# Loads of the output stage moved into the scan's block, and two pairs of scan products merged, in a float32 early-fusion kernel

## The chip, the cores and the metric

The kernel runs on one core of a Trainium2 chip. The metric is the time of one execution on the device in microseconds (us), as a median of several runs; lower is better. All arithmetic is float32.

## The reference, cut to what matters

Sixteen image patches and 128 text tokens give 144 time steps of a 256-wide feature for each of 64 batch rows. A recurrent cell runs over the 144 steps, one after the other, with a state of 4 blocks of 32 x 32 per batch row; its output goes through `W_out` and is added to `h`. A mixture of experts, gated by the mean over time, follows.

```python
def step(S, inp):
    logits_t, k_t, v_t, beta_t, q_t = inp
    ...
    uw = mask * softmax(logits_t); uw = uw / (uw.sum(-1) + 1e-8)   # top 2 of 4 blocks
    retrieved = einsum('bnij,bnj->bni', S, kn)
    delta = v_t - retrieved
    outer = delta[..., :, None] * kn[..., None, :]
    S_upd = tanh(beta_t[..., None] * S + outer)
    S_new = (1 - w) * S + w * S_upd
    Sq = einsum('bnij,bj->bni', S_new, q_t)
    block_out = Sq * (Sq * sigmoid(Sq))
    out_t = einsum('bn,bnd->bd', softmax(logits_t), block_out)
...
h = h + attn(layernorm(h))
h = h + ffn(layernorm(h))
```

## The kernel before, in words

The work runs in blocks, one behind the other; at the end of a block all engines wait for each other, and SP (SyncE, which issues nearly all transfers) waits for its last transfers. The blocks: embedding, projection and routing inputs in 18 groups of 8 time steps (NG = 18, T = 144); the router; the **scan**; the **output stage** in the same 18 groups; the gate; the experts; the sum and the stores.

The scan. A state `S` of 128 x 2048 per partition holds 16 slots, and each step works on it in two halves X = 0 and 1, so there are 288 half steps. For one half of one step:

- TensorE forms the outer products of `delta` and the keys on top of the decayed state (`outer`, L871), then the retrieval for the other half, which needs that half's new state (`retrieve`, L842), then it opens the next accumulations (`open_arg`, L859, twice; `seed_value`, L849; `spread_beta`, L855).
- ScalarE takes the tanh of the two quarters of the half, first a = 1 (L805), then a = 0 (L807), and copies GpSimd's decayed quarter into PSUM (L801).
- VectorE multiplies each tanh by its routing weight (`scaled`, L934, once per quarter), forms the other half's residual `delta` from the retrieval (`residual`, L928), adds both weighted quarters to `keep` (`new_state`, L940) and decays one quarter for the next step (`decay`, L924). Before, `half` orders them as: scaled of a = 1, residual, scaled of a = 0, new_state, decay.
- GpSimd decays the other quarter (L776) and forms `keep`, the state times one minus the weight, quarter by quarter (L780).

Every engine runs its own list in order; semaphores (`state_ready`, `tanh_ready`, `scaled_ready`, `keep_ready`, `r_ps`, `delta_ready`, ...) order the engines among themselves. Residuals of the steps are also the retrievals with `q`; SP writes them to DRAM after every fourth step (`flush`, L706), and each batch of 8 steps is read back as `seen` (`load_seen`, L718), turned into a gate on ScalarE (L813, L815) and stored (`store_gate`, L725).

The output stage. GpSimd forms z = gate x sq x sq x sm for a group (L1053, L1055, L1057) from two loads each of squares and gates; TensorE transposes z (`fold_in`, L1148), ScalarE copies it, TensorE multiplies by `W_out` (`product`, L1156), VectorE adds to `H` (L1113) and takes the statistics, ScalarE and VectorE normalise (L1095, L1134), TensorE transposes the result (`transposes`, L1166) and sums it over time (`time_sum`, L1172). In the turn of group g TensorE does fold_in(g + 1), transposes(g - 1), product(g + 1), time_sum(g - 1). SP's list in this block begins with the six weight transfers of the experts (L1023), goes on with the loads for groups 0 and 1 (L1027, L1030), the last step's gate (L1037 to L1041) and the loads from group 2 on, each behind `z_ready` of the group two before.

Of the kernel before, what the change touches and what calls it, by code (L numbers as in the profile page):

```python
# [20 lines left out]
P = 128  # L21
# [6 lines left out]
ds = bass.ds  # L28
# [5 lines left out]
def early_fusion_kernel(nc, patches, wtok, idx, embs, wtxt, w_in, w_proj, b_beta, w_out,  # L34
# [40 lines left out]
    with ExitStack() as whole:  # L75
# [70 lines left out]
        with ExitStack() as ctx:  # L146
# [29 lines left out]
            ex = sb(ctx, "ex", [P, TILES, 4])  # L176
            tot = sb(ctx, "tot", [P, TILES])
            rank = sb(ctx, "rank", [P, TILES, 4])
            cmp = sb(ctx, "cmp", [P, TILES, 4])
# [385 lines left out]
            with nc.Block() as block:  # L565
# [17 lines left out]
                @block.scalar  # L583
                def _(act):
                    act.wait_ge(logits_centred, 1)
                    nc.scalar.activation(ex[:], ex[:], ACT.Exp).then_inc(exp_ready, 1)
                    store_route(act, 1)

                @block.vector
                def _(dve):  # L590
# [11 lines left out]
                    nc.vector.tensor_tensor(ex[:], router_lg[:], per_tile(mx[:]),  # L602
                                            ALU.subtract).then_inc(logits_centred, 1)

                    link(nc.vector.memset(rank[:], 0.0))
# [8 lines left out]
                    link(nc.vector.tensor_scalar(rank[:], rank[:], 2.0, None, ALU.is_lt))  # L614
                    dve.wait_ge(exp_ready, 1)
                    link(nc.vector.tensor_reduce(tot[:], ex[:], AX.X, ALU.add))
                    link(nc.vector.reciprocal(tot[:], tot[:]))
                    link(nc.vector.tensor_tensor(ex[:], ex[:], per_tile(tot[:]), ALU.mult))
                    link(nc.vector.tensor_scalar(sm[:], ex[:], 0.5, None, ALU.mult))

                    link(nc.vector.tensor_tensor(ex[:], ex[:], rank[:], ALU.mult))
                    link(nc.vector.tensor_reduce(tot[:], ex[:], AX.X, ALU.add))
                    link(nc.vector.tensor_scalar(tot[:], tot[:], 1e-8, None, ALU.add))
                    link(nc.vector.reciprocal(tot[:], tot[:]))
                    link(nc.vector.tensor_tensor(ex[:], ex[:], per_tile(tot[:]), ALU.mult))
                    nc.vector.tensor_copy(rank[:], ex[:]).then_inc(route_ready, 1)
# [6 lines left out]
                @block.tensor  # L633
                def _(pe):
                    pe.wait_ge(route_ready, 1)
                    for k in range(3):
                        nc.tensor.transpose(
                            ps[0:NB * CT, k, 0:P],
                            rank[:, CT * k:CT * k + CT, :].rearrange("p t n -> p (t n)"), ident[:]).then_inc(route_ps, 1)


        with scan:
# [50 lines left out]
            with nc.Block() as block:  # L693
                @block.sync
                def _(sp):
# [68 lines left out]
                    load_seen(T // TG - 1)  # L764
                    store_gate(T // TG - 1)
# [7 lines left out]
                def _(pool):  # L773
                    def step(t, r, X):
# [144 lines left out]
                def _(dve):  # L919
# [12 lines left out]
                    def scaled(t, r, a, X):  # L932
                        dve.wait_ge(tanh_ready, t * 4 + (2 * X + (1 if a else 2) + PRIMED))
                        nc.vector.tensor_tensor(grouped(NEW[a][X]), grouped(NEW[a][X]), weight(r, 0, a, X),  # L934
                                                ALU.mult).then_inc(scaled_ready, 1)

                    def new_state(t, X):
                        dve.wait_ge(scaled_ready, t * 4 + (2 * X + 2))
                        dve.wait_ge(keep_ready, t * 4 + (2 * X + 2))
# [46 lines left out]
        with ExitStack() as ctx:  # L986
            sq, gate, z = (early[:, k * 2 * UNIT:(k + 1) * 2 * UNIT].rearrange("p (u j f) -> p u j f", u=2, j=NT)
                           for k in range(3))
# [12 lines left out]
            sq_in = [sem(f"sq_in{u}") for u in range(2)]  # L1001
# [15 lines left out]
            with nc.Block() as block:  # L1017
                @block.sync
                def _(sp):

                    for dst, src in ((wd_sb, w_down), (wu_sb, w_up), (gw_sb, gate_w), (iota_sb, iota8),
                                     (upb_sb, up_b), (downb_sb, down_b)):
                        sp.dma_start(dst[:], src).then_inc(gate_in, 16)  # L1023

                    def load(g, u):
                        for tp in range(2):
                            sp.dma_start(sq[B * tp:B * tp + B, u],  # L1027
                                         sq_d[:, ds(g * TG + 1, TG), :].rearrange("b (j tp) f -> tp b j f", tp=2)[tp]
                                         ).then_inc(sq_in[u], 16)
                            sp.dma_start(gate[B * tp:B * tp + B, u],  # L1030
                                         gate_d[:, ds(g * TG + 1, TG), :].rearrange("b (j tp) f -> tp b j f", tp=2)[tp]
# [601 lines left out]
```

## Time and profile before

| | us |
|---|---|
| median of 3 runs (1790.7 to 1792.24) | 1791.27 |
| the profiled execution, its own time | 1793.11 |
| its span, first to last instruction | 1791.2 |
| TensorE busy (13554 matmuls) | 1629.5, 91% |
| VectorE busy | 1385.0, 77% |
| GpSimd busy | 1209.9, 68% |
| ScalarE busy | 836.5, 47% |
| mean granted TensorE clock | 0.968 of 2.4 GHz |

PE is TensorE's matmuls, PEld its weight loads, DVE VectorE, ACT ScalarE, POOL GpSimd, SPq SyncE's queue of transfers. Shares of busy time are averages over stages with different limits, and TensorE's matmuls are pipelined with modelled ends, so its busy share is not its share of peak. In a timeline each row has a start, a length, the engine, the line of the kernel, the operation with the names it writes and reads, and how many like it were merged; in brackets stands how long the engine had been idle and who released it.

### The profile page before, as it was taken

To read this page: it belongs to the slowest core of one execution; us is meant where nothing else is said; L and a number is where in the kernel's file an instruction comes from. 1 tells how busy PE (TensorE), PEld (TensorE's weight loads), DVE (VectorE), ACT (ScalarE), POOL (GpSimd) and SP (SyncE) were. 2 spreads that over 40 slices of the span, in tenths; PEclk is the share of its full clock that TensorE was granted. 3 is DMA by queue.
4 is the path that set the end of the run, shared out by engine and by line. 5 is a ranking of instruction groups with operands and counts; after the bars stand their busy time and mean duration, and the time that the engine had idled before them with its cause. 6 is when DMAs were issued, how large, how long until landed. Compare 5 with 4: busy or idle time off the path is not lost. (4 is left out here: it accounts for less than half of the span.)

```text
span 1791.2 us, 42010 instructions
## 1 busy us (share of the span) xinstructions
PE 1629.5 (91%) x13554; PEld 1072.1 (60%) x13554; DVE 1385.0 (77%) x2476; ACT 836.5 (47%) x1490; POOL 1209.9 (68%) x1123
## 2 busy tenths in 40 slices
PE   7999999749999999999999999999999997597774
PEld 5666666426666666666666666666666664465773
DVE  4565655248999999999999999999999996376654
ACT  2555554414444444444444444444444443365667
POOL 6544440038888888888888888888888885562530
PEclk9999999859999999999999999999999998799998
DMA  3232323355546544554555454456545541430008
GB/s 126 60 90 72 91 70 90 76 115 108 93 109 115 99 99 102 120 100 107 114 104 98 110 111 98 107 109 120 95 110 114 89 103 37 129 96 24 1 1 211
DMA packets 176542, 171.07 MB, mean 96 GB/s; under 512 B 61557, under 2 KB 160368, under 8 KB 166788
## 3 DMA queue, kind: packets, MB, share of 16 engines
q1 hardware_dynamic: 168340, 165.71, 41.5%
q10 hardware_dynamic: 2928, 2.25, 0.6%
q0 software_dynamic: 5120, 1.05, 0.6%
q8 instruction: 97, 1.59, 0.4%
q14 instruction: 57, 0.47, 0.1%
HBM read 139.74 MB, written 44.02 MB: 103 GB/s over the span
## 5 line engine op out<-in xcount | busy, mean ns | idle before, releaser
L780 POOL TENSOR_TENSOR keep<-S,route 128x512 f32<-128x512 f32 x576 | 606.7, 1075 | 0.0
L776 POOL TENSOR_TENSOR decayed<-S,brep 128x512 f32<-128x512 f32 x288 | 375.1, 1302 | 175.4 <-DVE S L940 150.8
L871 PEld LDWEIGHTS ps<-delta,KV 16*128 16x128 f32 x4608 | 302.8, 186 | 263.5 <-DVE delta L928 181.8
L805 ACT ACTIVATE ps<-ps 128x512 f32<-128x512 f32 x288 | 167.6, 582 | 604.7 <-PE ps L871 604.7
L871 PE MATMUL ps<-delta,KV 16*128 16x128 f32 x4608 | 412.8, 297 | 23.8 <-ACT ps L801 4.2
L934 DVE TENSOR_TENSOR ps<-ps,route 128x512 f32<-128x512 f32 x576 | 399.9, 694 | 23.8 <-ACT ps L805 15.2
L940 DVE TENSOR_TENSOR S<-ps,keep 128x1024 f32<-128x1024 f32 x288 | 352.7, 1225 | 26.0
L855 PE MATMUL ps<-KV,consts_sb 128*128 128x512 f32 x576 | 296.9, 597 | 9.3 <-DVE zero L965 9.3
L924 DVE TENSOR_TENSOR ps<-ps,S 128x512 f32<-128x512 f32 x288 | 202.7, 704 | 57.3 <-DVE S L940 49.8
L859 PE MATMUL ps<-zero 128*128 128x512 bf16 x576 | 222.6, 386 | 0.0
L281 POOL DMA_INDIRECT xcat<-emb_dram,rel_g x128 | 127.7, 998 | 120.9 <-DVE xcat L307 80.8
L842 PE MATMUL ps<-S,held 128*32 128x128 f32 x4640 | 200.7, 291 | 2.4 <-DVE S L940 2.4
L801 ACT ACTIVATE ps<-decayed 128x512 f32<-128x512 f32 x288 | 173.3, 602 | 40.6 <-POOL decayed L776 27.7
L849 PE MATMUL ps<-KV,consts_sb 128*128 128x256 f32 x580 | 174.1, 382 | 0.0
L807 ACT ACTIVATE ps<-ps 128x512 f32<-128x512 f32 x288 | 166.5, 578 | 0.0
L842 PEld LDWEIGHTS ps<-S,held 128*32 128x32 f32 x4640 | 134.0, 158 | 38.2 <-DVE S L940 2.4
L855 PEld LDWEIGHTS ps<-KV,consts_sb 128*128 128x128 f32 x576 | 110.2, 191 | 24.8 <-issue 9.7
L859 PEld LDWEIGHTS ps<-zero 128*128 128x128 bf16 x576 | 55.9, 97 | 114.9 <-issue 114.8
L928 DVE TENSOR_TENSOR delta<-ps,consts_sb 128x256 f32<-128x256 f32 x290 | 119.9, 413 | 1.8 <-PE ps L842 1.8
L849 PEld LDWEIGHTS ps<-KV,consts_sb 128*128 128x128 f32 x580 | 114.2, 197 | 9.1 <-issue 1.5
L524 PE MATMUL ps<-wproj_sb,KV 128*128 128x420 f32 x288 | 107.2, 526 | 8.6 <-DVE KV L361 8.6
L484 PE MATMUL ps<-wtxt_sb,xcatT 128*128 128x256 f32 (+1 forms) x384 | 88.4, 379 | 0.0
(175 smaller groups left out, 1666.6 us busy)
## 6 DMA issues: line engine op xcount, KB each, us to landing
brep<-beta_dram SPq DMA_DIRECT2D x280, 256.0 KB, 4.9
kvb_dram<-opb SPq DMA_DIRECT2D x144, 96.0 KB
route<-route_dram SPq DMA_DIRECT2D x72, 128.0 KB, 2.8
out_dram<-held SPq DMA_DIRECT2D x36, 256.0 KB, 3.2
keyT_dram<-kT SPq DMA_DIRECT2D x18, 256.0 KB, 2.4
beta_dram<-kvb_dram SPq DMA_DIRECT2D x18, 256.0 KB
KV<-kvb_dram SPq DMA_DIRECT2D x288, 16.0 KB
KV<-kvb_dram SPq DMA_DIRECT2D x36, 128.0 KB
```

The costliest lines, as they stand in the source:

```text
L776: nc.gpsimd.tensor_tensor(decayed[:, X], S[:, at(1, X)], brep[:, (r // 2) % 2, r % 2, X * UNIT:(X + 1) * UNIT], ALU.mult).then_inc(decayed ...
L780: nc.gpsimd.tensor_tensor(grouped(keep[:, at(a, X)]), grouped(S[:, at(a, X)]), weight(r, 1, a, X), ALU.mult).then_inc(keep_ready, 1)
L801: nc.scalar.activation(ARG[1][X], decayed[:, X], ACT.Copy).then_inc(seed_b, 1)
L805: nc.scalar.activation(NEW[1][X], ARG[1][X], ACT.Tanh).then_inc(tanh_ready, 1)
L842: mm = nc.tensor.matmul(ps[32 * c:32 * c + 32, X, m * P:(m + 1) * P], key_columns(r // TG, r % TG, s), S[:, f0:f0 + P], start=False, stop= ...
L849: nc.tensor.matmul(R[X], spread_v, KV[:, r // TG, r % TG, 2 * X:2 * X + 2, :].rearrange("p m f -> p (m f)"), start=True, stop=False)
L855: nc.tensor.matmul(BETA, spread_b[X], KV[:, r // TG, r % TG].rearrange("p x f -> p (x f)"), start=True, stop=True).then_inc(beta_ps, 1)
L859: nc.tensor.matmul(ARG[a][X], zero16[:, 0:P], zero16[:], start=True, stop=False).then_inc(arg_open[a], 1)
L871: mm = nc.tensor.matmul(ARG[a][X][:, u * P:(u + 1) * P], KV[32 * c:32 * c + 16, r // TG, r % TG, 2 * X + m, :], delta[32 * c:32 * c + 16, ...
L924: nc.vector.tensor_tensor(ARG[0][X], BETA, S[:, at(0, X)], ALU.mult).then_inc(decay_a, 1)
L934: nc.vector.tensor_tensor(grouped(NEW[a][X]), grouped(NEW[a][X]), weight(r, 0, a, X), ALU.mult).then_inc(scaled_ready, 1)
L940: nc.vector.tensor_tensor(S[:, of_half(X)], new_half(X), keep[:, of_half(X)], ALU.add).then_inc(state_ready, 2)
```

## The change

1. The scan. `scaled` multiplies both quarters of a half in one product of 128 x 1024, GpSimd's two `keep` products of a half become one of 128 x 1024, and VectorE's order per half becomes residual, scaled, new_state, decay. The counts of the semaphores follow. The routing table is stored in the order of the state's slots, and one access pattern covers the weights of a half: a permutation takes the place of the identity in the router's three transposes (`by_place`, a fifth plane of the constants).
2. The transfers. The squares and gates of groups 0 and 1 are loaded by SP at the end of the scan's last batch, ahead of the last gate store; the gates get a buffer of their own. In the output stage SP starts with the last step's squares, then loads groups 2 and 3 behind the products of groups 0 and 1, then stores the last gate, and only then issues the six weight transfers of the experts.
3. Three small buffers of the router lie in the gather buffer instead of their own.

```diff
+        sq = early[:, 0:2 * UNIT].rearrange("p (u j f) -> p u j f", u=2, j=NT)
+        gate = sb(whole, "gate", [P, 2, NT, P])
+        sq_in = [sem(f"sq_in{u}") for u in range(2)]
+
+        def load_gated(sp, g, u):
+            for tp in range(2):
+                for dst, src in ((sq, sq_d), (gate, gate_d)):
+                    sp.dma_start(dst[B * tp:B * tp + B, u],
+                                 src[:, ds(g * TG + 1, TG), :].rearrange("b (j tp) f -> tp b j f", tp=2)[tp]
+                                 ).then_inc(sq_in[u], 16)
...
-        consts_sb, consts_in = sb(scan, "consts_sb", [P, 4, P]), sem("consts_in")
+        consts_sb, consts_in = sb(scan, "consts_sb", [P, 5, P]), sem("consts_in")
+        by_place = consts_sb[:, 4, :]
...
                     for k in range(3):
-                        nc.tensor.transpose(
-                            ps[0:NB * CT, k, 0:P],
-                            rank[:, CT * k:CT * k + CT, :].rearrange("p t n -> p (t n)"), ident[:]).then_inc(route_ps, 1)
+                        nc.tensor.matmul(
+                            ps[0:NB * CT, k, 0:P], rank[:, CT * k:CT * k + CT, :].rearrange("p t n -> p (t n)"),
+                            by_place, start=True, stop=True).then_inc(route_ps, 1)
...
-            def weight(r, h, a, X):
-                w = route[:, r // TG, (r % TG) // 2, :, r % 2, h, 8 * a + 4 * X:8 * a + 4 * X + 4]
-                return w.rearrange("p n s -> p s n").unsqueeze(3).to_broadcast([P, 4, NB, NS])
+            def weight(r, h, X):
+                w = route[:, r // TG, (r % TG) // 2, :, r % 2, h, 8 * X:8 * X + 8]
+                return w.rearrange("p n s -> p s n").unsqueeze(3).to_broadcast([P, 8, NB, NS])
...
                     load_seen(T // TG - 1)
+                    for u in range(2):
+                        load_gated(sp, u, u)
                     store_gate(T // TG - 1)
...
-                        for a in (1, 0):
-                            nc.gpsimd.tensor_tensor(grouped(keep[:, at(a, X)]), grouped(S[:, at(a, X)]),
-                                                    weight(r, 1, a, X), ALU.mult).then_inc(keep_ready, 1)
+                        nc.gpsimd.tensor_tensor(grouped(keep[:, of_half(X)]), grouped(S[:, of_half(X)]),
+                                                weight(r, 1, X), ALU.mult).then_inc(keep_ready, 1)
...
-                    def scaled(t, r, a, X):
-                        dve.wait_ge(tanh_ready, t * 4 + (2 * X + (1 if a else 2) + PRIMED))
-                        nc.vector.tensor_tensor(grouped(NEW[a][X]), grouped(NEW[a][X]), weight(r, 0, a, X),
+                    def scaled(t, r, X):
+                        dve.wait_ge(tanh_ready, t * 4 + (2 * X + 2 + PRIMED))
+                        nc.vector.tensor_tensor(grouped(new_half(X)), grouped(new_half(X)), weight(r, 0, X),
                                                 ALU.mult).then_inc(scaled_ready, 1)
...
                     def half(t, r, X, other, last):
-                        scaled(t, r, 1, X)
                         residual(other[0], r + (1 if X else 0), 1 - X)
-                        scaled(t, r, 0, X)
+                        scaled(t, r, X)
                         new_state(t, X)
...
                 @block.sync
                 def _(sp):
 
+                    sp.wait_ge(flushed[0], 64 * (T // 8 + 1) + PRIMED)
+                    sp.dma_start(last_sq[:], sq_d[:, T, :]).then_inc(last_in, 16)
+                    for u in range(2):
+                        sp.wait_ge(z_ready, u + 1 + PRIMED)
+                        load_gated(sp, 2 + u, u)
+                    sp.wait_ge(last_ready, 2)
+                    sp.dma_start(gate_d[:, T, :], last_gate[:]).then_inc(last_out, 16)
                     for dst, src in ((wd_sb, w_down), (wu_sb, w_up), (gw_sb, gate_w), (iota_sb, iota8),
                                      (upb_sb, up_b), (downb_sb, down_b)):
                         sp.dma_start(dst[:], src).then_inc(gate_in, 16)
...
-                    for g in range(2):
-                        load(g, g)
-                    sp.wait_ge(flushed[0], 64 * (T // 8 + 1) + PRIMED)
-                    sp.dma_start(last_sq[:], sq_d[:, T, :]).then_inc(last_in, 16)
-                    sp.wait_ge(last_ready, 2)
-                    sp.dma_start(gate_d[:, T, :], last_gate[:]).then_inc(last_out, 16)
                     sp.wait_ge(last_out, 16)
-                    with sp.Fori(1, NG // 2) as i:
+                    with sp.Fori(2, NG // 2) as i:
                         for u in range(2):
                             sp.wait_ge(z_ready, i * 2 + (u - 1 + PRIMED))
-                            load(i * 2 + u, u)
+                            load_gated(sp, i * 2 + u, u)
```

How the lists move. First VectorE in the scan, from one decay to the next new state, before (L924 decay, L934 scaled, L928 residual, L940 new state; what an instruction waits for stands in brackets):

```order
L924 TENSOR_TENSOR ps<-ps,S 128x512 [waits arg_open0,beta_ps]
L934 TENSOR_TENSOR ps<-ps,route 128x512 [waits tanh_ready]
L928 TENSOR_TENSOR delta<-ps,consts_sb 128x2x128 [waits r_ps]
L933 REGISTER_ALU
L934 TENSOR_TENSOR ps<-ps,route 128x512 [waits tanh_ready]
L940 TENSOR_TENSOR S<-ps,keep 128x1024 [waits keep_ready,scaled_ready]
```

The same stretch of the change (L937 decay, L941 residual, L947 scaled, L953 new state):

```order
L937 TENSOR_TENSOR ps<-ps,S 128x512 [waits arg_open0,beta_ps]
L941 TENSOR_TENSOR delta<-ps,consts_sb 128x2x128 [waits r_ps]
L946 REGISTER_ALU
L947 TENSOR_TENSOR ps<-ps,route 128x1024 [waits tanh_ready]
L953 TENSOR_TENSOR S<-ps,keep 128x1024 [waits keep_ready,scaled_ready]
```

One product less per half; the residual stands first behind the decay, and the one product left waits for the second tanh.

Then SP from the last load of `seen` to the first loads of the output stage, before (L718 seen, L725 gate store, L706 flush, L1023 weights, L1027 and L1030 squares and gates, L1037 the last squares):

```order
L718 DMA seen<-sq_dram 64x4x128 [waits sq_out1,sq_out0,gate_out]
...
L725 DMA gate_dram<-seen 64x4x128 [waits seen_ready]
...
L706 DMA sq_dram<-delta 4x4x128 [waits delta_ready,gate_out]
L706 DMA sq_dram<-delta 4x4x128 x3
...
L1023 DMA wd_sb<-w_down_dram 128x1024
L1023 DMA wu_sb<-w_up_dram 128x2048
...
L1027 DMA held<-sq_dram 64x4x128
L1030 DMA held<-gate_dram 64x4x128
...
L1037 DMA last_sq<-sq_dram 64x128 [waits sq_out0]
L1039 DMA gate_dram<-last_gate 64x128 [waits last_ready]
```

And of the change, to the weights (L730 seen, L112 squares and gates, L737 gate store, L718 flush, L1032 last squares, L1037 last gate, L1040 weights):

```order
L730 DMA seen<-sq_dram 64x4x128 [waits sq_out1,sq_out0,gate_out]
...
L112 DMA held<-sq_dram 64x4x128
L112 DMA gate<-gate_dram 64x4x128
...
L737 DMA gate_dram<-seen 64x4x128 [waits seen_ready]
...
L718 DMA sq_dram<-delta 4x4x128 [waits delta_ready,gate_out]
...
L1032 DMA last_sq<-sq_dram 64x128 [waits sq_out0]
L112 DMA held<-sq_dram 64x4x128 [waits z_ready]
...
L1037 DMA gate_dram<-last_gate 64x128 [waits last_ready]
L1040 DMA wd_sb<-w_down_dram 128x1024
L1040 DMA wu_sb<-w_up_dram 128x2048
```

Eight loads (each row of L112 stands for four) now come before the gate store and the flush, eight more before the last gate, and the weights after all of these.

## Rows read from the trace of the kernel before

**Rows 1.** Stretches: us, busy us (instructions) of PE, PEld, DVE, ACT, POOL; PEclk; DMA share, GB/s.

```profile
415.00:1500.00 1085.00, 1065.87 (x10650) 666.96 (x10648) 995.90 (x1402) 488.49 (x874) 943.49 (x842) 1.00 0.52 104
...
1547.80:1554.60 6.80, 5.09 (x18) 4.64 (x19) 2.33 (x11) 2.55 (x4) 4.99 (x5) 0.50 0.28 79
```

**Rows 2.** Timeline of TensorE over one half of the scan.

```profile
903.26 1.50 PE L871 MATMUL ps<-delta,KV 16*128 16x128 f32 x16
...
904.68 0.69 PE L842 MATMUL ps<-S,held 128*32 128x128 f32 x16
...
907.13 0.38 PE L871 MATMUL ps<-delta,KV 16*128 16x128 f32 x2
```

**Rows 3.** Timeline of ScalarE and VectorE in the same half.

```profile
904.80 0.58 ACT L805 ACTIVATE ps<-ps 128x512 f32<-128x512 f32 x1 [2.19 <-PE ps L871]
...
905.29 0.58 ACT L807 ACTIVATE ps<-ps 128x512 f32<-128x512 f32 x1
...
905.41 0.70 DVE L934 TENSOR_TENSOR ps<-ps,route 128x512 f32<-128x512 f32 x1
...
906.02 0.41 DVE L928 TENSOR_TENSOR delta<-ps,consts_sb 128x256 f32<-128x256 f32 x1
...
906.36 0.69 DVE L934 TENSOR_TENSOR ps<-ps,route 128x512 f32<-128x512 f32 x1
...
907.13 1.22 DVE L940 TENSOR_TENSOR S<-ps,keep 128x1024 f32<-128x1024 f32 x1
```

**Rows 4.** Timeline: an early and a late retrieval, the last new state and last retrieval.

```profile
409.22 0.69 PE L842 MATMUL ps<-S,held 128*32 128x128 f32 x16
...
1504.66 0.69 PE L842 MATMUL ps<-S,held 128*32 128x128 f32 x16
...
1510.56 1.22 DVE L940 TENSOR_TENSOR S<-ps,keep 128x1024 f32<-128x1024 f32 x1
...
1511.84 1.10 PE L842 MATMUL ps<-S,held 128*32 128x128 f32 x16 [2.04 <-DVE S L940]
```

**Rows 5.** Timeline of SP's queue and GpSimd from the scan's end.

```profile
1506.44 2.57 SPq L706 DMA_DIRECT2D sq_dram<-delta  x4
...
1512.10 1.31 SPq L718 DMA_DIRECT2D seen<-sq_dram  x2
...
1517.07 1.29 SPq L725 DMA_DIRECT2D gate_dram<-seen  x2
...
1520.23 1.29 SPq L706 DMA_DIRECT2D sq_dram<-delta  x4
...
1523.10 0.38 SPq L1023 DMA_DIRECT2D wd_sb<-w_down_dram  x1
...
1525.97 0.65 SPq L1027 DMA_DIRECT2D held<-sq_dram  x1
...
1531.29 0.61 SPq L1037 DMA_DIRECT2D last_sq<-sq_dram  x1
...
1531.98 1.26 POOL L1053 TENSOR_TENSOR held<-held 128x512 f32<-128x512 f32 x1 [24.08 <-DMA held<-gate_dram]
...
1540.30 0.69 SPq L1027 DMA_DIRECT2D held<-sq_dram  x1
```

**Rows 6.** Timeline of the output stage's first groups.

```profile
1545.28 1.73 DVE L1134 TENSOR_SCALAR held<-held,mv_m,rstd_m 128x256 f32<-128x256 f32 x2
...
1545.59 1.26 POOL L1053 TENSOR_TENSOR held<-held 128x512 f32<-128x512 f32 x1 [6.19 <-DMA held<-gate_dram]
...
1549.51 1.12 PE L1148 MATMUL ps<-ident,held 128*128 128x128 f32 x4 [5.12 <-POOL held L1057]
...
1550.42 1.91 PE L1166 MATMUL ps<-ident,held 128*128 128x128 f32 x8
...
1557.57 1.04 PE L1166 MATMUL ps<-ident,held 128*128 128x128 f32 x8
...
1562.30 0.66 PE L1148 MATMUL ps<-ident,held 128*128 128x128 f32 x4
```

More of the change, by code:

```diff
@@ L175, in early_fusion_kernel @@
             mx = sb(ctx, "mx", [P, TILES])
-            ex = sb(ctx, "ex", [P, TILES, 4])
+            ex, rank, cmp = (xcat[:, u].rearrange("p j w -> p (j w)")[:, 0:TILES * 4].rearrange("p (k n) -> p k n", n=4)
+                             for u in range(3))
             tot = sb(ctx, "tot", [P, TILES])
-            rank = sb(ctx, "rank", [P, TILES, 4])
-            cmp = sb(ctx, "cmp", [P, TILES, 4])
             routeT = xcatT[:, 0:2].rearrange("p j k c -> p (j k) c").rearrange("p (k h) c -> p k h c", k=3)
@@ L585, in _ @@
                     act.wait_ge(logits_centred, 1)
[L586 removed]
+                    nc.scalar.activation(ex, ex, ACT.Exp).then_inc(exp_ready, 1)
                     store_route(act, 1)
@@ L601, in _ @@
                     link(nc.vector.tensor_reduce(mx[:], router_lg[:], AX.X, ALU.max))
-                    nc.vector.tensor_tensor(ex[:], router_lg[:], per_tile(mx[:]),
+                    nc.vector.tensor_tensor(ex, router_lg[:], per_tile(mx[:]),
                                             ALU.subtract).then_inc(logits_centred, 1)
-                    link(nc.vector.memset(rank[:], 0.0))
+                    link(nc.vector.memset(rank, 0.0))
                     for m in range(3):
@@ L613, in _ @@
                                                             ALU.add, ALU.subtract))
-                    link(nc.vector.tensor_scalar(rank[:], rank[:], 2.0, None, ALU.is_lt))
+                    link(nc.vector.tensor_scalar(rank, rank, 2.0, None, ALU.is_lt))
                     dve.wait_ge(exp_ready, 1)
-                    link(nc.vector.tensor_reduce(tot[:], ex[:], AX.X, ALU.add))
+                    link(nc.vector.tensor_reduce(tot[:], ex, AX.X, ALU.add))
                     link(nc.vector.reciprocal(tot[:], tot[:]))
[L618 to L622, printed above, removed]
+                    link(nc.vector.tensor_tensor(ex, ex, per_tile(tot[:]), ALU.mult))
+                    link(nc.vector.tensor_scalar(sm[:], ex, 0.5, None, ALU.mult))
+                    link(nc.vector.tensor_tensor(ex, ex, rank, ALU.mult))
+                    link(nc.vector.tensor_reduce(tot[:], ex, AX.X, ALU.add))
                     link(nc.vector.tensor_scalar(tot[:], tot[:], 1e-8, None, ALU.add))
                     link(nc.vector.reciprocal(tot[:], tot[:]))
-                    link(nc.vector.tensor_tensor(ex[:], ex[:], per_tile(tot[:]), ALU.mult))
-                    nc.vector.tensor_copy(rank[:], ex[:]).then_inc(route_ready, 1)
+                    link(nc.vector.tensor_tensor(ex, ex, per_tile(tot[:]), ALU.mult))
+                    nc.vector.tensor_copy(rank, ex).then_inc(route_ready, 1)
                     for k in range(3):
@@ L986, in early_fusion_kernel @@
         with ExitStack() as ctx:
-            sq, gate, z = (early[:, k * 2 * UNIT:(k + 1) * 2 * UNIT].rearrange("p (u j f) -> p u j f", u=2, j=NT)
-                           for k in range(3))
+            z = early[:, 4 * UNIT:6 * UNIT].rearrange("p (u j f) -> p u j f", u=2, j=NT)
             zT = early[:, 6 * UNIT:7 * UNIT].rearrange("p (j c) -> p j c", j=NT)
@@ L1000, in early_fusion_kernel @@
             zT_ps, zT_ready, y_ps, h2_ready = sem("zT_ps"), sem("zT_ready"), sem("y_ps"), sem("h2_ready")
-            sq_in = [sem(f"sq_in{u}") for u in range(2)]
             z_step, z_ready = sem("z_step"), primed["z_ready"]
@@ L1594 @@
                            A(L0_attn_W_q), A(L0_attn_W_router)], 0).T
-    consts = np.zeros((128, 4, 128), np.float32)
+    consts = np.zeros((128, 5, 128), np.float32)
     for g in range(4):
@@ L1602 @@
             consts[32 * X + 48 + g, 1 + X, 32 * g:32 * g + 32] = 1.0
+    for b in range(128):
+        a, X = b // 8 % 2, b // 4 % 2
+        consts[b, 4, b // 16 * 16 + 8 * X + 4 * (a if X else 1 - a) + b % 4] = 1.0
     up = A(L0_ffn_up_w).transpose(2, 0, 1)
```

13 lines of the change are left out of this document (3 added, 10 removed).

## Prediction, made before the changed kernel was run

> **What bounds the kernel now.** I read the page's slices first, then the stretches, then the timeline of one half step of the scan, and last the timeline of the scan's end. The scan fills 1085 us of the 1791.2 us span at a granted clock of 1.00 (2.4 GHz), and there TensorE is busy 1065.87 us, VectorE 995.90 and GpSimd 943.49 [rows 1]. Three engines are close together, so shares don't say which one sets the pace. The timeline does. In one half TensorE starts its outer product at 903.26, the retrieval of the other half at 904.68 and the next outer product at 907.13 [rows 2]: 1.42 + 2.45 = 3.87 us, with no idle time shown in any of these rows. Retrievals start at 409.22 and, 283 halves later, at 1504.66 [rows 4]: 1095.44 / 283 = 3.871 us per half over the whole scan. TensorE's own steps therefore make up the period. VectorE would allow a shorter one: its last product starts at 906.36 and runs 0.69, the new state follows at 907.13 with 1.22 [rows 3], and that state, ready at about 908.35, waits until TensorE is free for its retrieval at 904.68 + 3.87 = 908.55 [rows 2]. Some 0.2 us per half lie idle between the two.
>
> Behind the scan nothing is hidden. SP walks through a chain of transfers: flush of the last residuals at 1506.44, load of seen at 1512.10, gate store at 1517.07, last flush at 1520.23, and the next block's first transfer at 1523.10 [rows 5]. GpSimd starts the first group's product only at 1531.98, released by the gate load [rows 5], and the third group's at 1545.59 after 6.19 us of idling for another load [rows 6].
>
> **The merged products.** Per half VectorE had two products of 0.69 us [rows 3], 576 in all, and now has one of 128x1024. The nearest row is the new state, also 128x1024 with one PSUM input, 1.22 us [rows 3]; I take 1.23. The far end is no saving at all, 2 x 0.69 = 1.38. The work saved, 0.15 us x 288 = 43 us, is off the path while TensorE is full, so I book **0**. What matters is the chain that the merge makes longer: the product may no longer start on the first tanh, it waits for the second. From the rows: outer product to first tanh 904.80 - 903.26 = 1.54, to the second 0.49, its length 0.58 [rows 2, 3]; then the merged product 1.23, the step to the dependent new state 907.13 - (906.36 + 0.69) = 0.08, the new state 1.22 [rows 3]. Two hand-overs between engines remain. The nearest row is the last retrieval, which truly waited and started 0.06 after its state (1510.56 + 1.22 = 1511.78, then 1511.84) [rows 4]. With 0.06 twice the retrieval could start 5.26 us after the outer product; TensorE gets there at 1.42 + 3.87 = 5.29 anyway. So 0.03 us is left, and the scan keeps its pace, just. In the old order the residual stood behind the first product: that started at 905.41, the residual at 906.02 [rows 3]. Now it takes the product's place behind the decay, 0.61 earlier. TensorE has no use for that inside the scan, where its queue is full; the last flush has, since SP waits for the last residual.
>
> GpSimd's two keep products become one: 0, because GpSimd, at 87% of the scan [rows 1], has room, and the result is wanted only by the half's next new state, a whole period later. The three routing transposes become three products with a permutation and the constants grow by a quarter: 0, as that block ends with SP's transfers and the constants load beside the first stage; should it show after all, it is three short products, a few tenths. The routing buffers that now lie in the gather buffer change no instruction.
>
> **The scan's end.** The eight loads of the first two groups move in front of the gate store. Before, eight such issues took 1531.29 - 1525.97 = 5.32 us of SP [rows 5]. New times: flush 1506.44 - 0.61 = 1505.83; seen keeps its distance of 5.66 (the flush has to land), 1511.49; its own two issues take 1.31 [rows 5], so the loads run from about 1512.83 to 1518.15. The gate store, at 1517.07 before, comes at 1518.15, over a us later, and everything queued behind it on SP with it; from it to the last flush 3.16 and from there to the next block 2.87 [rows 5], 1524.18. The block begins 1.1 later, but the loads have landed and the six weight issues no longer stand ahead: GpSimd starts at about 1524.2 instead of 1531.98, **7.8 earlier**.
>
> **The third group.** Its load used to wait for the last gate store to land and began at 1540.30 [rows 5]. Now it waits only for the first group's product: a product reaches TensorE 1549.51 - 1545.59 = 3.92 after its start [rows 6], so SP issues at 1528.1. The load needs 1545.59 - 1540.30 = 5.29 [rows 5, 6]: data at 1533.4, TensorE's transposes for that group at 1537.3, 12.2 earlier than 1549.51. The first group's normalised rows move only with the 7.8: VectorE's start of 1545.28 plus its 1.73 [rows 6] becomes 1539.2. The transposes of that group, 1550.42 before [rows 6], follow them: 1539.2, **11.2 earlier**. Behind this the stage keeps its own rhythm, in which each group waits for TensorE, ScalarE and VectorE in turn and not for a load. The second group's product, which follows the first's on GpSimd, is at no point what TensorE waits for.
>
> The clock adds to it. From 1547.80 to 1554.60 it stood at 0.50 (1.2 GHz) [rows 1], after TensorE had idled 5.12 us for the third group [rows 6]. These transposes took 1.91 us; the next group's, at 1557.57 and 2.4 GHz, took 1.04 [rows 6]. The idling now shrinks to two pieces of under 1.5 us; if the clock stays up, the transposes and the product behind them come out some 2 us shorter. I count half, **1.0**, and keep 0 and 2 as ends.
>
> **The sum.** 11.2 + 1.0 = **12.2 us less**. The profiled execution took 1793.11, 1.84 above the median of 1791.27 for the three runs; it would come to 1780.9, and the median to **1779.1**. The weight issues cost nothing more where they are now, behind the fourth group's loads: the experts that use them start after the last group. The store of the last gate row also moves behind those loads, where SP first waits for the second group's product; behind it stand the weights and the fifth group's loads, which need the third group's product at about 1537 in any case, and only the last group reads that row. If this cover is gone, the price is that of the third rival.
>
> **Rivals.** *The merged product stretches the scan.* For it: only 0.03 us is spare in a chain that each half runs through once in two periods. Against it: each of its terms is a row, and the product's is the surest. At its far ends the product takes 1.38 and the last hand-over the 0.20 by which the state precedes its retrieval today; the chain then grows by 0.15 + 0.14 = 0.29, exceeds by 0.26, and since two periods share that, costs 0.13 x 288 = 37 us: 1816. It eats the gain from 0.11 us of added chain on (0.08 over, 0.04 x 288 = 12 us); 0.06 over leaves 1788.
>
> *VectorE is the bound after all.* For it: 92% busy in the scan [rows 1]. Against it: the state lies ready 0.2 us before its use, in 283 equal periods. If it were the bound, the 43 us would come out too: 1736. The Trainium skill (Perfetto Trace Analysis, Identifying the Most-Contended Engine) warns that matmul busy time is a poor measure for TensorE and would have one look at the other engines' occupancy; by that rule VectorE comes first here and the time would be 1736. My reading rests on start times, not on busy shares, so I give it little.
>
> *The transfers collide.* The weights, 1.5 MB by their shapes, are now issued at about 1535, in front of the fifth group's loads. Before, weights and one group's loads took 1531.98 - 1523.10 = 8.9 us together [rows 5]; by that the fifth group's data are there at 1544 and its product 3.92 later at 1548, while TensorE, which began on it at 1562.30 [rows 6], is ready for it 12.2 earlier at 1550; 2 us are spare. Should the queue move at half that pace, 9 us slip, and 8 of the gain come back: 1787; half of that gives 1783. The Trainium skill (DMA: Bandwidth & Descriptors, Queues, rings and completion order) says that descriptors of one ring are consumed in the order in which they were put there; by that rule the fifth group's loads wait for all of the weights, which is the case priced here.
>
> **Chances.** Forecast (1776 to 1782): 0.66. Collision (1783 to 1787): 0.13. Stretched scan: 0.17, of which 0.05 small enough to stay a gain, 0.06 about even, 0.06 slower. VectorE as the bound: 0.04. A change of 0.2% (3.6 us) is about what a measurement here can tell. Faster 0.66 + 0.13 + 0.05 + 0.04 = 0.88; same 0.06; slower 0.06. The range, 1775.5 to 1788, holds the forecast with both ends of the clock term (-11.2 and -13.2) and a us or two for the hand-overs, the collision, and the small stretch; left out are the rest of the stretch and the VectorE case, 0.16.
>
> **What would show it.** Retrievals 3.87 us apart as before, with the state ready about 0.1 instead of 0.2 ahead; the merged product at 1.23; the first group's product on GpSimd 12.7 us after SP's last load of seen, where it was 19.9; no wait of 6 us before the third; TensorE's transposes for the first group 11 us earlier; a fifth group without a load wait. Wrong would be a retrieval that shows VectorE's state as its releaser in half after half, or a group that waits for its load behind the weights.

## The result, and the profile after

The changed kernel takes **1787.33 us** (median of 13 runs), the kernel before, on the same chip, 1791.29; the ratio is 0.9975 (95% interval 0.9966 to 0.9984). Faster, by 4.0 us where 12.2 were forecast. The profiled execution took 1788.02, span 1786.3: 4.9 less than the span before. Lines of the scan stand 12 to 14 further down than before, those behind the output stage's loads by 1.

**The scan.** TensorE and VectorE in the half step shown in [rows 2, 3], from the timeline of the changed kernel, and one line of its groups (busy us, mean ns of one | idle time ahead, its releaser):

```profile
903.09 1.50 PE L884 MATMUL ps<-delta,KV 16*128 16x128 f32 x16
904.52 0.69 PE L855 MATMUL ps<-S,held 128*32 128x128 f32 x16
...
906.96 1.27 PE L884 MATMUL ps<-delta,KV 16*128 16x128 f32 x12
```

```profile
903.19 1.23 DVE L953 TENSOR_TENSOR S<-ps,keep 128x1024 f32<-128x1024 f32 x1
...
905.27 0.42 DVE L941 TENSOR_TENSOR delta<-ps,consts_sb 128x256 f32<-128x256 f32 x1
905.74 1.23 DVE L947 TENSOR_TENSOR ps<-ps,route 128x1024 f32<-128x1024 f32 x1
907.06 1.22 DVE L953 TENSOR_TENSOR S<-ps,keep 128x1024 f32<-128x1024 f32 x1
```

```profile
L855 PE MATMUL ps<-S,held 128*32 128x128 f32 x4640 | 200.6, 291 | 2.6 <-DVE S L953 2.6
```

The merged product takes 1.23. The state is ready at 904.42, 0.10 ahead of its retrieval. Over the whole kernel retrievals wait 2.6 us for a state, of which the two behind the last half steps take 0.35 and 1.98. The outer products are 3.87 us apart, as before.

**The scan's end.** SP's queue, then GpSimd, then TensorE, against [rows 5, 6]:

```profile
1505.80 2.49 SPq L718 DMA_DIRECT2D sq_dram<-delta  x4
1511.26 1.31 SPq L730 DMA_DIRECT2D seen<-sq_dram  x2
1512.61 0.62 SPq L112 DMA_DIRECT2D held<-sq_dram  x1
...
1517.91 1.29 SPq L737 DMA_DIRECT2D gate_dram<-seen  x2
1521.06 1.29 SPq L718 DMA_DIRECT2D sq_dram<-delta  x4
1523.92 0.54 SPq L1032 DMA_DIRECT2D last_sq<-sq_dram  x1
1527.70 0.64 SPq L112 DMA_DIRECT2D held<-sq_dram  x1
...
1534.70 0.59 SPq L1040 DMA_DIRECT2D wd_sb<-w_down_dram  x1
```

```profile
1523.95 1.26 POOL L1054 TENSOR_TENSOR held<-gate,held 128x512 f32<-128x512 f32 x1 [16.14 <-POOLq L705]
...
1532.76 1.27 POOL L1054 TENSOR_TENSOR held<-gate,held 128x512 f32<-128x512 f32 x1 [1.38 <-DMA gate<-gate_dram]
...
1545.47 1.28 POOL L1054 TENSOR_TENSOR held<-gate,held 128x512 f32<-128x512 f32 x1 [4.91 <-DMA gate<-gate_dram]
```

```profile
1536.68 0.66 PE L1149 MATMUL ps<-ident,held 128*128 128x128 f32 x4 [0.54 <-POOL held L1058]
1539.52 1.97 PE L1167 MATMUL ps<-ident,held 128*128 128x128 f32 x8 [2.18 <-DVE held L1135]
...
1546.21 1.04 PE L1167 MATMUL ps<-ident,held 128*128 128x128 f32 x8
...
1550.94 0.66 PE L1149 MATMUL ps<-ident,held 128*128 128x128 f32 x4
```

Each time is within 0.7 us of the forecast: flush 1505.80 (1505.83), first product 1523.95 (1524.2), third group at TensorE 1536.68 (1537.3), first transposes 1539.52 (1539.2; 1550.42 before). The fifth group, though, waits 4.91 us for its load, which stands behind the weights.

**Where the gain went.** The gate's first row on ScalarE comes at the end of the output stage; of before, then of the change:

```profile
1645.90 1.28 ACT L1250 ACT_TABLE_LOAD   x1 [0.27 <-PEq L1017]
```

```profile
1635.86 1.28 ACT L1251 ACT_TABLE_LOAD   x1 [0.27 <-PEq L1027]
```

There 10.0 us are gained. The 36 stores at the very end, as one row of SP's timeline (start of the first issue, us to the end of the last), of before and of the change:

```profile
1750.21 38.08 SPq L1556 DMA_DIRECT2D out_dram<-held  x36
```

```profile
1741.53 41.89 SPq L1557 DMA_DIRECT2D out_dram<-held  x36
```

They begin 8.7 us earlier and take 3.8 us longer, although neither their code nor their transfers were touched. So of the 10.0 us 1.4 are gone ahead of the stores (0.5 from the gate's first row to the final stage's first copy, 0.9 from there to the first store) and 3.8 in them. In the trace SP issues a group every 2.112 us before and every 2.350 us now (median of the rounds), steadily from the fourth round on.

### The profile page after: what moved, and what is told of

Its sections match the earlier page's. It is cut to its first block and busy times, and to the rows that moved or that the text cites. A ratio compares the mean times of both kernels' runs of the same rounds, so it can differ in the third digit from the quotient of the medians.

```text
span 1786.3 us, 41272 instructions
## 1 busy us (share of the span) xinstructions
PE 1608.3 (90%) x13412; PEld 1073.4 (60%) x13557; DVE 1384.0 (77%) x2188; ACT 836.5 (47%) x1490; POOL 1169.7 (65%) x835
## 3 DMA queue, kind: packets, MB, share of 16 engines
q0 software_dynamic: 5120, 1.05, 0.7%
## 5 line engine op out<-in xcount | busy, mean ns | idle before, releaser
L793 POOL TENSOR_TENSOR keep<-S,route 128x1024 f32<-128x1024 f32 x288 | 566.6, 1967 | 0.0
L953 DVE TENSOR_TENSOR S<-ps,keep 128x1024 f32<-128x1024 f32 x288 | 352.7, 1225 | 27.4 <-DVE ps L947 1.9
L947 DVE TENSOR_TENSOR ps<-ps,route 128x1024 f32<-128x1024 f32 x288 | 355.0, 1233 | 10.1
L937 DVE TENSOR_TENSOR ps<-ps,S 128x512 f32<-128x512 f32 x288 | 202.4, 703 | 55.7 <-DVE S L953 49.9
L872 PE MATMUL ps<-zero 128*128 128x512 bf16 x431 | 164.9, 383 | 0.0
L941 DVE TENSOR_TENSOR delta<-ps,consts_sb 128x256 f32<-128x256 f32 x290 | 123.2, 425 | 16.5 <-PE ps L855 12.3
```

Source lines behind the costliest of these rows:

```text
L793: nc.gpsimd.tensor_tensor(grouped(keep[:, of_half(X)]), grouped(S[:, of_half(X)]), weight(r, 1, X), ALU.mult).then_inc(keep_ready, 1)
L872: nc.tensor.matmul(ARG[a][X], zero16[:, 0:P], zero16[:], start=True, stop=False).then_inc(arg_open[a], 1)
L937: nc.vector.tensor_tensor(ARG[0][X], BETA, S[:, at(0, X)], ALU.mult).then_inc(decay_a, 1)
L947: nc.vector.tensor_tensor(grouped(new_half(X)), grouped(new_half(X)), weight(r, 0, X), ALU.mult).then_inc(scaled_ready, 1)
L953: nc.vector.tensor_tensor(S[:, of_half(X)], new_half(X), keep[:, of_half(X)], ALU.add).then_inc(state_ready, 2)
```

## Experiments

Kernels below are timed beside the kernel before on the same chip; its median was 1791.05 for the shifts by twelve and by eight, the merge alone and the loads alone with the loop shifted; 1791.81 for the control, the two places of the weights and the changed kernel with straight stores; 1790.57 for the other three kernels with straight stores; and 1791.08, one run, for the shifts by four and by sixteen.

**The store loop's place.** Counted in the trace from 0, each loop once, SP's program has 844 instructions before and 852 now; the loop that issues the stores (L1554) has ten and stands at 839 to 848 instead of 831 to 840. Idle instructions ahead of it, twelve in the changed kernel and eight in the kernel before, shift the loop and the three instructions behind it, and nothing else:

```diff
+                for _ in range(12):
+                    sp.drain()
                 with sp.Fori(0, NG) as g:
```

> The changed kernel with twelve idle instructions on SP ahead of the loop that issues the stores, so that only this loop stands elsewhere in SP's program. Theory 1 (the loop's own rounds became longer because of where it now stands in SP's program: 2.35 us a group against 2.11): the issues come every 2.11 us again, 17 rounds give back about 4.0 us, and the time is about 1783.3. Rival (the stores themselves are slower, 225 GB/s against 250, by the memory or by what runs beside them): the issues still come every 2.35 us and the time stays at 1787.3.

Measured 1781.43, ratio 0.9941 (0.9924 to 0.9958), 1.9 below the 1783.3 that the loop alone would give. SP's stores:

```profile
1738.58 38.08 SPq L1559 DMA_DIRECT2D out_dram<-held  x36
```

> The kernel before with eight idle instructions on SP ahead of the same loop, which puts it where the changed kernel has it. Theory 1: its issues come every 2.35 us, and the time rises by about 4.0 us to 1795.3. Rival (the stores themselves): nothing moves, 2.11 us and 1791.3, within 0.5 us.

Measured 1795.38, ratio 1.0018 (1.0008 to 1.0028):

```profile
1749.69 42.05 SPq L1558 DMA_DIRECT2D out_dram<-held  x36
```

Both ways round theory 1 (the loop's place) holds: 38.1 and 42 us go with that place, in either kernel. The memory and what runs beside it had no part in these 4 us.

> The changed kernel with four idle instructions ahead of the store loop instead of twelve. Theory 1 in its exact form (a line at a fixed place in SP's program, which the loop's ten instructions straddle, and crossing it costs about 0.08 us each way): the line still lies inside the loop, four instructions nearer its head, so the issues stay at 2.35 us, but the longer gap now stands inside the round, between the fourth and the fifth of its ten instructions, and no longer ahead of the ninth. Rival (any shift of the loop frees it, since only that one position was bad): 2.11 us.

> The changed kernel with sixteen idle instructions ahead of the store loop. Theory 1: the whole loop lies behind the line, 2.11 us. Rival (what counts is the loop's place within each sixteen instructions, which is now that of the changed kernel again): 2.35 us.

Measured 1785.23 and 1779.40, one run each; the rows, of 4 and of 16:

```profile
1738.85 41.81 SPq L1559 DMA_DIRECT2D out_dram<-held  x36
```

```profile
1736.32 38.06 SPq L1559 DMA_DIRECT2D out_dram<-held  x36
```

The gaps tell more than the sums. Worked out from starts and ends of SP's instructions: ns of rest ahead of each of the ten instructions of a round, median of 13 rounds (the ninth adds to the counter, the tenth branches back, so the first figure is the rest behind the branch):

```
                 1    2    3    4    5    6    7    8    9   10
before         119   51   49   45   31   43   42   31   51   38
changed        201   50   41   52   54   42   42   44  131   59
shifted by 4   211   53   50   41  131   57   45   39   45   33
shifted by 12  119   52   48   45   31   43   42   31   51   38
shifted by 16  119   52   48   45   31   43   42   31   51   38
```

The changed loop rests some 0.08 us more ahead of its ninth instruction and again behind the branch. Shifted by 4, the first of these moves to the fifth instruction, four nearer the head; shifted by 12 or 16, both are gone. So there is a line at a fixed place in SP's program, ahead of instruction 847, and a loop that straddles it pays at each crossing. The two crossings make 0.16 of the 0.24 us by which a round is longer; what is left is spread over smaller gaps and slightly longer issues of the same round.

**One part of the change at a time.** The merged products alone: in the kernel before, `weight`, `keep`, the routing order and `half` as after the change, loads and weights untouched:

```diff
-                        scaled(t, r, 1, X)
                         residual(other[0], r + (1 if X else 0), 1 - X)
-                        scaled(t, r, 0, X)
+                        scaled(t, r, X)
                         new_state(t, X)
```

> The kernel before with only the merged products of the scan; loads and weights as before. My forecast booked the merge at 0: a half stays at 3.87 us and the scan ends within 0.5 us. If the experts' rounds on VectorE and GpSimd, which also move in the program with it, are what costs the changed kernel 0.6 us between output stage and final stage, the time is 1791.9; if the merge shortens the scan's end as the profile of the changed kernel could hide, it is below 1790.5; if the longer wait of the merged product costs, a half is over 3.88 us and the time over 1794.

Measured 1791.60, ratio 1.0003 (0.9991 to 1.0015): nothing. The stretch of [rows 1], with the merge alone:

```profile
415.00:1500.00 1085.00, 1065.66 (x10657) 666.83 (x10650) 993.46 (x1121) 488.87 (x876) 903.22 (x561) 1.00 0.52 104
```

VectorE's busy time falls from 995.90 to 993.46, not by 43 us: the residual between the two products starts 0.09 us before the first one's end, and the second product starts 0.07 before the residual's [rows 3], and a stretch counts such time once. From residual and products to the new state VectorE took 907.13 - 905.41 = 1.72 us [rows 3]; now it takes 907.06 - 905.27 = 1.79.

The loads alone, with the loop shifted: the changed kernel with these edits of `half` and its helpers undone, and the routing transposes with them:

```diff
+                        scaled(t, r, 1, X)
                         residual(other[0], r + (1 if X else 0), 1 - X)
-                        scaled(t, r, X)
+                        scaled(t, r, 0, X)
```

> The changed kernel with the scan's products apart as before, and with the store loop shifted as in the first run. If the loads alone carry the gain, it stands where the first run stands, less the 0.5 us of the experts' rounds: 1782.8; the first group's transposes come at 1539.5 (10.9 us earlier than before). Rival (merged products and loads are needed together): the transposes come less than 6 us earlier and the time is over 1787.

Measured 1781.19, ratio 0.9935 (0.9917 to 0.9952). The first group's transposes:

```profile
1537.31 1.97 PE L1169 MATMUL ps<-ident,held 128*128 128x128 f32 x8 [2.18 <-DVE held L1137]
```

They come 13.1 us sooner than before, of which 3.0 are this scan's (last retrieval 1508.80 against 1511.84): the other 10 come without the merge, and the loads carry the gain alone.

**The weights' place.** First the changed kernel once more, as a control:

> The changed kernel, unaltered, once more, so that the next three have it on the same chip. 1787.3 if nothing else differs, stores issued every 2.35 us. If the size of the gain depends on where TensorE's clock rises in the output stage, this execution shows the stretches at 1.2 GHz behind the scan elsewhere than the first one (1508.6 to 1532.5 and 1539.4 to 1542.8), and the end of that stage moves with them by up to 2 us.

Measured 1786.15, ratio 0.9969 (0.9957 to 0.9981). This profiled execution took 1784.07, 3.95 us less than the first. TensorE stood at 1.2 GHz from 1506.9 to 1537.6 and not again before 1629, and the gate's first row came at 1632.77 instead of 1635.86; its stores took 42.13 us. Its scan ended 1.8 us earlier (last retrieval 1510.88 against 1512.72), the output stage took 1.2 less.

In the two kernels that follow, the store loop is shifted by twelve as well (lines left out of the edits). First the weights behind the last loads:

```diff
-                    for dst, src in ((wd_sb, w_down), (wu_sb, w_up), (gw_sb, gate_w), (iota_sb, iota8),
-                                     (upb_sb, up_b), (downb_sb, down_b)):
-                        sp.dma_start(dst[:], src).then_inc(gate_in, 16)
                     sp.wait_ge(last_out, 16)
                     with sp.Fori(2, NG // 2) as i:
...
+                    for dst, src in ((wd_sb, w_down), (wu_sb, w_up), (gw_sb, gate_w), (iota_sb, iota8),
+                                     (upb_sb, up_b), (downb_sb, down_b)):
+                        sp.dma_start(dst[:], src).then_inc(gate_in, 16)
                     sp.wait_ge(gate_in, 16 * 6)
```

> The store loop shifted as before, and the expert weights issued behind the last group's loads instead of ahead of the fifth's. Theory (the fifth group's load waits behind the weights, and GpSimd carries that delay of 1.1 to 1.3 us through the stage): GpSimd starts the fifth group at about 1540.6 instead of 1544 to 1545, its load wait of 4.9 us goes, the output stage ends 1.2 us earlier and the time is 1780.2 against 1781.4 for the shifted loop alone. Rival (TensorE sets the pace of these groups, the load wait is hidden): the wait goes, and the time stays within 0.4 us.

Measured 1781.86, ratio 0.9946 (0.9933 to 0.9960). GpSimd at the fifth group:

```profile
1541.76 1.27 POOL L1054 TENSOR_TENSOR held<-gate,held 128x512 f32<-128x512 f32 x1 [1.60 <-DMA gate<-gate_dram]
```

Against the changed kernel with the shifted loop the wait shrinks from 3.94 to 1.60, the group starts 2.5 us earlier, and the time stays within 0.4 us, as the rival in the expectation has it. No time hangs on this load. Now the weights ahead of everything in the block:

```diff
+                    for dst, src in ((wd_sb, w_down), (wu_sb, w_up), (gw_sb, gate_w), (iota_sb, iota8),
+                                     (upb_sb, up_b), (downb_sb, down_b)):
+                        sp.dma_start(dst[:], src).then_inc(gate_in, 16)
                     sp.wait_ge(flushed[0], 64 * (T // 8 + 1) + PRIMED)
```

> The store loop shifted, and the expert weights issued first in the output stage's block, as before the change; the first two groups' loads stay in the scan's last batch. If the weights' new place is a part of the gain, the third group's product on GpSimd comes 2 to 5 us later than 1532.5 and its transposes with it, and the time is 1783 to 1786. If the loads of the first groups carry it alone, the time is within 0.5 us of the shifted loop alone, 1781.4.

Measured 1780.25, ratio 0.9935 (0.9922 to 0.9949). The third group's product on GpSimd:

```profile
1531.71 1.27 POOL L1054 TENSOR_TENSOR held<-gate,held 128x512 f32<-128x512 f32 x1 [1.75 <-DMA gate<-gate_dram]
```

It comes no later, and the time is no longer: the weights' new place is worth nothing. The time is 1.2 us below the shifted loop's 1781.43, more than the 0.5 expected, but that one ran on another chip, and the intervals of the two ratios overlap.

**The stores without a loop:**

```diff
-                with sp.Fori(0, NG) as g:
+                for g in range(NG):
                     sp.wait_ge(sum_ready, g + 1 + PRIMED)
```

> The changed kernel with the 36 stores issued by straight code on SP, without a loop. If SP's rounds alone bound the final stage, SP needs about 1.4 us a group and the sums set the pace at 1.9 us: 3.6 us less than the shifted loop, 1777.8. If the transfers bound it as well from 250 GB/s on (2.1 us a group of 512 KB), the time is that of the shifted loop, 1781.4, with SP's issues bunched ahead of their landings.

Measured 1779.67, ratio 0.9931 (0.9918 to 0.9945), between the two:

```profile
1738.35 36.48 SPq L1557 DMA_DIRECT2D out_dram<-held  x36
```

The issues take 1.6 us less, but each takes a median of 3.9 us to land instead of 3.2: part of what SP saves may go to the transfers. In the three other kernels with straight stores, below, the issues take 34.8 to 35.8 us.

> The kernel before with the 36 stores issued by straight code, so that no loop's place counts at the end, for comparison with the changed kernel written so (1779.7). If the change itself does what was forecast (11.2 + 1.0 us between the scan's end and the end of the output stage) and only the store loop hid it, this kernel stands at 1789.8 and the difference of the two is 10 to 12 us. If something else of the change costs 4 us, the difference is 6 to 8 us, by a time of 1786 to 1788 here or a later end of the scan there.

Measured 1788.16, ratio 0.9991 (0.9980 to 1.0002). Between the two kernels with straight stores the medians differ by 8.5 us; the quotient of their ratios, 0.9931 / 0.9991 = 0.9940, makes it 10.7. That is the change without the loop's accident, at the lower end of the 10 to 12 expected or under it.

> The changed kernel with the scan's products apart as before and the stores issued by straight code. If the merged products are worth nothing, it stands with the changed kernel written so, 1779.7, within 0.7 us, and about 12 us below the kernel before. If the merge gains or costs something, it shows here as more than 1 us.

Measured **1778.68**, ratio 0.9937 (0.9924 to 0.9949), the lowest median of all and 9.5 below the kernel before written so on the same chip. It is 1.0 below the changed kernel with straight stores, measured on another chip, while its ratio is the higher one: the two can't be told apart, and the merge isn't needed.

**The third group's load.** Straight stores, and in the output stage's block the old order: weights, last squares, last gate store, the wait for it, then the loads from the third group on.

```diff
-                    for u in range(2):
-                        sp.wait_ge(z_ready, u + 1 + PRIMED)
-                        load_gated(sp, 2 + u, u)
                     sp.wait_ge(last_ready, 2)
...
                     sp.wait_ge(last_out, 16)
-                    with sp.Fori(2, NG // 2) as i:
+                    with sp.Fori(1, NG // 2) as i:
```

> The changed kernel with straight stores, and in the output stage's block weights, last squares and last gate store first and the third group's loads behind the wait for that store, as before the change: of the transfers only the first two groups' loads are moved. If the third group's earlier load is a part of the gain, as forecast, that load is issued at about 1533 instead of 1528, its product on GpSimd starts at about 1538 instead of 1532.7, TensorE's transposes of the first group, which stand behind the third group's in its queue, come at about 1543 instead of 1539.4, and the time is 1783 (1782 to 1785). If the first two groups' loads carry the gain alone, the transposes stay at 1539.5 and the time at 1779.7.

Measured 1782.97, ratio 0.9956 (0.9943 to 0.9969). SP's load, GpSimd's product and TensorE's transposes:

```profile
1532.87 0.66 SPq L112 DMA_DIRECT2D held<-sq_dram  x1
```

```profile
1538.08 1.26 POOL L1051 TENSOR_TENSOR held<-gate,held 128x512 f32<-128x512 f32 x1 [7.49 <-DMA gate<-gate_dram]
```

```profile
1542.90 1.91 PE L1164 MATMUL ps<-ident,held 128*128 128x128 f32 x8
```

Every time is within 0.2 us of what was expected. Of the gain, some 3.3 us (1782.97 - 1779.67; the transposes come 3.4 later) belong to the third group's earlier load and the rest to the first two groups'.

## Why the prediction missed

**The step that failed is "The sum".** It took the 12.2 us of the output stage as the end's, so that all behind it would move whole. That held to the gate, where 11.5 came (below); not for the stores. The change gave SP eight instructions more ahead of the loop, the loop came to straddle the line, and 17 rounds x (2.350 - 2.112) = 4.0 us were given back where the diff changes nothing. The prediction had counted those issues by their time on SP and not by their place in its program. Two experiments settle it: freed of it the changed kernel stands at 1781.43, burdened with it the kernel before stands at 1795.38. The measured 1787.33 lies inside the stated range, where the full collision had its place (1787). That is chance: no term of the range had the store loop in it.

**The first groups: right.** Of 7.8 us at GpSimd 8.0 came, of 11.2 at the first transposes 10.9, and the third group's part proved itself when undone. At the gate's first row three kernels with the old transfers and without the merge stand at 1645.90, 1645.24 and 1644.28 (mean 1645.1), eight executions of the change (as it is, twice, and with loop, stores or weights placed otherwise) at 1631.67 to 1635.86 (mean 1633.6): 11.5 against the 12.2 forecast.

**The clock: mis-sized, and not one number.** The forecast let 1.0 stand for "stays up or not". In three of these eight executions TensorE fell back to 1.2 GHz around the first transposes (1539.4 to 1542.8 in the first, transposes 1.97 us), in one ten us later, in four not at all (1.10 with the shifted loop). The gate rows of the three lie at 1634.3 in the mean, of the four at 1633.1, 1.2 apart: between 0 and 2, as the ends were set, and neither value stands for all runs. But the two sets overlap (1633.0 to 1635.9 and 1631.7 to 1634.2), so 1.2 is no clean price of the clock. The idle pieces were 0.54 and 2.18 us in the first execution, where the forecast had two of under 1.5. And the three that fell back had come up earlier behind the scan (1.2 GHz from 1508.6 to 1532.5 in the first, from 1508.0 to 1538.8 with the shifted loop), which the forecast did not see.

**The merge: nothing, but not for the whole reason given.** The scan kept its pace and the state stood 0.1 us ahead, as forecast. The 43 us of saved work did not exist on VectorE, so its rival at 1736 had no ground. And the pace isn't quite the same: from the first retrieval behind 404 to the last one before 1505, five profiled executions with separate products show 3.8692 to 3.8708 us a half, ten with the merged one 3.8722 to 3.8735; 0.003 x 284 = 0.8 us lost. Why was not tried.

**The collision: the wait came, the loss didn't.** The fifth group did wait 4.91 us, against "a fifth group without a load wait". Its z was ready at 1548.30 + 1.05 = 1549.35, and TensorE, without a wait, turned to it at 1550.94: the spare time, forecast at 2 us, was 1.6. Taking the weights out of its way changed no time, so the wait cost nothing. The rival's price was also added up wrong: 9 us of slip less 2 spare are 7, not 8.

**What stays open.** Profiled executions say 11.5 at the gate, less 0.4 in the experts (from the gate's first row to the final stage's first copy 99.28 to 99.44 us in the three old kernels, 99.38 to 100.08 in the eight new executions), less 4.0 in the stores: 7.1. The medians say 4.0 and 5.7. With the loop freed they say 9.6 on one chip (1791.05 - 1781.43), still 2.6 under the forecast. The profiled execution of before lay 1.8 above its median, those of the change 0.7 above and 2.1 below, and two executions of the unaltered changed kernel lay 3.95 apart, of which the clock's steps explain a part at most. The 0.4 are within that scatter too; they go with the merge rather than with the loads (99.12 to 99.49 in the five kernels without it, 99.38 to 100.48 in the ten executions with it), and why was not tried.

## What to carry to other kernels

An edit has an effect on loops that it does not touch: instructions added on an engine, here SP, move all of its later loops, so in the profile after, compare a short loop's period where an engine's issues set the pace, even in a stage that the diff leaves alone. Before a small gain or loss is put down to the idea, shift the suspected loop alone by a few idle instructions, in the new kernel and in the old one. And work saved on an engine is what the start-to-start times of a chain lose, not the sum of its instructions' lengths, which may overlap.

## What the runs showed of the hardware

- A line in SP's program costs about 0.08 us at each crossing even when the loop on it is ten instructions long: 2.35 instead of 2.11 us a round. In SP's round of the scan, 371 instructions, rests of some 0.35 us (elsewhere 0.03 to 0.04 between the same kinds) stand behind 28, 156 and 284 of them, before and after the change: lines are 128 instructions apart. Counted from the program's start they stand ahead of 335, 463 and 591, and the store loop's line, ahead of 847, is 2 x 128 further on. On a first pass, in every trace, a rest of 0.35 to 0.46 us stands ahead of 79, 207 and 719; on the later passes of the loop that holds 79, of 75 instructions, it is 0.14 there, and 0.21 behind the branch, in both kernels. A loop at 839 to 848 straddles the line ahead of 847, one at 843 to 852 too; those at 851 to 860, 855 to 864 and 831 to 840 do not.
- The Trainium skill (Runtime: NRT & Kernel Launch, Instruction fetch mechanics) says that an engine's instructions are refilled in blocks of 256 and that the cost of crossing a block is mostly hidden. Here the lines stand 128 apart, and in a loop whose engine sets the pace the crossing is not hidden: 4 us of 1787. Whether these lines are the ends of such blocks, no run shows.
- 36 stores of 256 KB take 38.08 us with SP's issues 2.11 us a group, and 34.8 to 36.5 us with issues in straight code (four kernels). In straight code each store takes 3.8 to 3.9 us to land instead of 3.2, as if the transfers began to queue; what holds them was not tried.
